# The first stage of a decoder layer on eight cores: others' tokens, value weights and first projections in another order

## The edit

- The two halves of the first weights (query, keys) are two loads with a semaphore each. The others' tokens are loaded right behind them, then the value weights of group 0 in two pairs, with the rotary tables between the pairs.
- VectorE takes the others' means, roots and low parts right behind the low parts of the first weights. The low parts of the value weights come after: chunks 0 and 1 behind the others' chain, 2 and 3 behind the rotary tables.
- The first query and keys, and the values of tiles 0 and 1 for chunks 0 and 1, are asked by turns: first all matmuls that need only high parts of the weights, then those with their low parts. The others' keys come ahead of most values, and values of chunks 2 and 3 come last for all tiles.
- The root of the variance in this stage is no longer a bit trick with three Newton steps on VectorE, but a Sqrt on ScalarE, a reciprocal and one Newton step. ScalarE loads the Sqrt table first and the Exp table later.
- The warm-up matmuls read a tile of zeros instead of the identity, and the filler before the first query is 6 matmuls instead of 9.
- GpSimd starts with head 1's weights after the low parts of the value weights, not after the diagonal. Each chunk of group 1's value weights is loaded once its chunk of group 0 is done, instead of once all four are.

The rest of the diff renumbers a semaphore's counts and moves helper functions.

```diff
-FIRST_WAIT = 9
+FIRST_WAIT = 6
-NEWTON = [1.0]
-for _ in range(3):
-    NEWTON.insert(0, float(np.cbrt(-NEWTON[0] / 2)))
-RSQRT_SEED = float(0x5F3759DF) + float(np.log2(-NEWTON[0])) * 2 ** 23 - 2.0 ** 31
...
+        zeros = swap[:, 0:P]
...
                     sp.dma_start(wo_raw[:, u % 2, :], wo_in[u - 2]).then_inc(s_wo[u % 2], 16)
             def value_weights(g, c):
-                needs(sp, s_wv_lo, KC * (g - 1) + c + 1 if g > 1 else KC * g)
+                needs(sp, s_wv_lo, KC * (g - 1) + c + 1)
                 sp.dma_start(wv_raw[:, c, :], wv_in[g, :, c, :]).then_inc(s_wv[c], 16)
             def ffn_codes(d):
...
             tokens(0)
             tokens(1)
-            head_weights(0)
-            for c in range(KC):
-                value_weights(0, c)
+            sp.dma_start(wqk_raw[:, 0, 0, :], wqk_in[0, :, 0, :]).then_inc(s_first_in, 16)
+            sp.dma_start(wqk_raw[:, 0, 1, :], wqk_in[0, :, 1, :]).then_inc(s_wqk[0], 16)
             tokens(2)
             tokens(3)
+            value_weights(0, 0)
+            value_weights(0, 1)
             sp.dma_start(rope_t[:, :, :], rope_in).then_inc(s_rope, 16)
+            value_weights(0, 2)
+            value_weights(0, 3)
             head_weights(1)
             sp.dma_start(mask[:, :], mask_in).then_inc(s_mask, 16)
             for c in range(KC):
...
                 pool.wait_ge(s_cinv, t + 1)
                 pool.tensor_scalar(xe[:, t, :], xe[:, t, :], cross_inv[:, t:t + 1], None, ALU.mult).then_inc(s_cnorm, 1)
-            pool.wait_ge(s_diag, TT)
+            pool.wait_ge(s_wv_lo, KC)
             lo_of_query_key_weights(1)
             for c in range(KC):
                 lo_of_value_weights(1, c)
...
                     needs(pe, s_vl, splits_before(g, t))
                 rows = slice(t * P, (t + 1) * P)
                 for c in chunks:
-                    if g == t == 0:
+                    if g == 0:
                         pe.wait_ge(s_wv_lo, c + 1)
                     last = product(bank[values_bank(g, t)][:, :], xT_hi[:, c, rows], xT_lo[:, c, rows],
                                    wv_hi[:, g % 2, c, :], wv_lo[:, g % 2, c, :], c == 0, c == KC - 1)
                 if KC - 1 in chunks:
                     last.then_inc(s_v, 1)
+            def first_values(c, of_lo):
+                pe.wait_ge(s_xt_lo, QT)
+                pe.wait_ge(s_wv_lo if of_lo else s_wv_hi, c + 1)
+                hi, lo = wv_hi[:, 0, c, :], wv_lo[:, 0, c, :]
+                for t in range(QT):
+                    dst, rows = bank[values_bank(0, t)][:, :], slice(t * P, (t + 1) * P)
+                    if of_lo:
+                        pe.matmul(dst, xT_hi[:, c, rows], lo, start=False, stop=False)
+                    else:
+                        pe.matmul(dst, xT_hi[:, c, rows], hi, start=c == 0, stop=False)
+                        pe.matmul(dst, xT_lo[:, c, rows], hi, start=False, stop=False)
+            def in_three_turns(dst, qk, tokens, x_parts, w_hi_done, w_lo_done):
+                parts = [(wh_hi[:, 0, qk, c * HD:(c + 1) * HD], wh_lo[:, 0, qk, c * HD:(c + 1) * HD],
+                          xT_hi[:, c, tokens], xT_lo[:, c, tokens]) for c in range(KC)]
+                pe.wait_ge(w_hi_done, 1)
+                pe.wait_ge(s_xt_hi, x_parts)
+                for c, (hi, lo, xhi, xlo) in enumerate(parts):
+                    pe.matmul(dst, hi, xhi, start=c == 0, stop=False)
+                pe.wait_ge(s_xt_lo, x_parts)
+                for c, (hi, lo, xhi, xlo) in enumerate(parts):
+                    pe.matmul(dst, hi, xlo, start=False, stop=False)
+                pe.wait_ge(w_lo_done, 1)
+                for c, (hi, lo, xhi, xlo) in enumerate(parts):
+                    last = pe.matmul(dst, lo, xhi, start=False, stop=c == KC - 1)
+                return last
             def first_query():
-                pe.wait_ge(s_first_lo, 1)
-                pe.wait_ge(s_xt_lo, QT)
-                for c in range(KC):
-                    cols = slice(c * HD, (c + 1) * HD)
-                    last = product(bank[Q_BANK][:, 0:Q], wh_hi[:, 0, 0, cols], wh_lo[:, 0, 0, cols],
-                                   xT_hi[:, c, 0:Q], xT_lo[:, c, 0:Q], c == 0, c == KC - 1)
-                last.then_inc(s_proj[0], 1)
+                in_three_turns(bank[Q_BANK][:, 0:Q], 0, slice(0, Q), QT, s_first_hi, s_first_lo).then_inc(s_proj[0], 1)
             def first_keys(others):
-                pe.wait_ge(s_wqk_lo, 1)
-                pe.wait_ge(s_xt_lo, (QT, TT)[others])
                 tokens = slice(Q, S) if others else slice(0, Q)
-                for c in range(KC):
-                    cols = slice(c * HD, (c + 1) * HD)
-                    last = product(bank[K_BANK][:, tokens], wh_hi[:, 0, 1, cols], wh_lo[:, 0, 1, cols],
-                                   xT_hi[:, c, tokens], xT_lo[:, c, tokens], c == 0, c == KC - 1)
+                last = in_three_turns(bank[K_BANK][:, tokens], 1, tokens, (QT, TT)[others], s_wqk_hi, s_wqk_lo)
                 if others:
                     last.then_inc(s_proj[1], 1)
...
                     last = pe.transpose(bank[TURNED_BANKS[c]][:, t * P:(t + 1) * P], xe[:, t, c * P:(c + 1) * P], ident[:, :])
                 last.then_inc(s_ct, 1)
-            def keep_clock(count, dst):
+            def keep_clock(count, dst, src=ident[:, :]):
                 for _ in range(count):
-                    pe.matmul(bank[dst][:, 0:P], ident[:, :], ident[:, :], start=True, stop=True)
+                    pe.matmul(bank[dst][:, 0:P], src, src, start=True, stop=True)
+            pe.wait_ge(s_zeros, 1)
+            keep_clock(WARM_UP, SA_BANK, zeros)
             pe.wait_ge(s_const, 2)
-            keep_clock(WARM_UP, SA_BANK)
             transpose_x(0)
             transpose_x(1)
             keep_clock(FIRST_WAIT, O_BANK + 1)
             first_query()
             first_keys(False)
-            values(0, 0)
-            values(0, 1, range(1))
             transpose_x(2)
             transpose_x(3)
-            values(0, 1, range(1, KC))
+            first_values(0, False)
+            first_values(1, False)
+            first_keys(True)
             rows_of_roots()
-            first_keys(True)
-            values(0, 2)
-            values(0, 3)
+            first_values(0, True)
+            first_values(1, True)
+            for t in range(QT, TT):
+                values(0, t, range(2))
+            for t in range(TT):
+                values(0, t, range(2, KC))
             for s in range(H - 1):
                 scores(s)
...
                 act.activation(xe[:, t, :], bank[CROSS[t]][:, :], ACT.Exp, bias=cross_neg[:, t:t + 1],
                                accum_out=cross_sum[:, t:t + 1]).then_inc(s_cexp, 1)
+            def deviations(tiles, count):
+                n = slice(tiles[0], tiles[-1] + 1)
+                act.wait_ge(s_var, count)
+                act.activation(ln_std[:, n], ln_mv[:, n, 1], ACT.Sqrt, bias=scaled_eps[:, :], scale=ROOT_SCALE).then_inc(s_std, 1)
+            def load_table(function):
+                act.wait_ge(s_const, 4)
+                act.activation(ln_std[:, TT:TT + 1], scaled_eps[:, :], function)
+            load_table(ACT.Sqrt)
+            deviations(range(QT), 1)
             hi_of_x(0)
             hi_of_x(1)
+            act.wait_ge(s_first_in, 16)
+            copy(wh_hi[:, 0, 0, :], wqk_raw[:, 0, 0, :], s_first_hi)
             act.wait_ge(s_wqk[0], 16)
-            copy(wh_hi[:, 0, 0, :], wqk_raw[:, 0, 0, :], s_first_hi)
             copy(wh_hi[:, 0, 1, :], wqk_raw[:, 0, 1, :], s_wqk_hi)
-            for c in range(KC):
-                hi_of_value_weights(0, c)
-            copy_values(0, 0)
+            deviations(range(QT, TT), 2)
+            hi_of_value_weights(0, 0)
             hi_of_x(2)
             hi_of_x(3)
+            for c in range(1, KC):
+                hi_of_value_weights(0, c)
             hi_of_query_key_weights(1)
+            load_table(ACT.Exp)
             hi_of_value_weights(1, 0)
             hi_of_value_weights(1, 1)
-            copy_values(0, 1)
+            copy_values(0, 0)
             hi_of_qk(0, 0)
             hi_of_qk(0, 1)
+            copy_values(0, 1)
             hi_of_value_weights(1, 2)
             hi_of_value_weights(1, 3)
             copy_values(0, 2)
...
                 dve.wait_ge(s_ce, t + 1)
                 dve.tensor_reduce(cross_neg[:, t:t + 1], bank[CROSS[t]][:, :], AX.X, ALU.max, negate=True).then_inc(s_cmax, 1)
-            def means_of(tiles):
+            def means_of(tiles, count):
                 for t in tiles:
                     dve.wait_ge(s_x[t], 16)
                     moments = norm_moments(t)
-                norm_mean(tiles, moments)
+                in_turn(moments)
+                for t in tiles:
+                    last = dve.bn_aggr(ln_mv[:, t, :], ln_stats[:, t, 0:1, :].rearrange("p a s -> p (a s)"))
+                last.then_inc(s_var, 1)
+                dve.wait_ge(s_var, count)
```

(96 more changed lines are left out.)

## The program it belongs to

```python
x = x + attention(layernorm(x), Wq, Wk, Wv, Wo)          # 16 heads of 128, rotary, causal
x = x + cross(layernorm(x), ctx, Wq, bq, Wk, bk)         # mixes the 512 columns by a softmax over them
x = x + ffn(layernorm(x), gate, up, down)                # 4-bit weights, hidden 4096, tanh gelu

def layernorm(x, eps=1e-5):
    return (x - mean(x)) / sqrt(var(x) + eps)
```

## Where the time went without the edit

| what | value |
|---|---|
| times of three runs | 358.03, 380.55, 400.81 us (median 380.55) |
| the profiled execution: its own time | 357.83 us |
| the profiled execution: span of the slowest core | 355.8 us |
| spans of the eight cores | 354.8 to 355.8 us |
| granted TensorE clock, mean | 1.0 on seven cores, 0.999 on one |
| TensorE matmul busy | 348.5 us, 98% of the span |
| VectorE busy | 312.6 us, 88% |
| ScalarE busy | 201.1 us, 57% |
| GpSimd busy | 83.0 us, 23% |
| chain that ended last | PE 87%, DVE 6%, DMA 3%, issue 2%, others 2% |

### Its profile

The page is one execution under the profiler, slowest core; times in us unless marked ns, Lnnn a source line. Parts: engine busy times, 40 slices in busy tenths (PEclk is TensorE's granted clock), DMA queues, the critical chain, the costliest instruction groups (busy, mean ns, idle before and its releaser), DMA issues.

```text
span 355.8 us, 5990 instructions; the slowest of 8 cores (354.8 to 355.8 us)
## 1 busy us (share of the span) xinstructions
PE 348.5 (98%) x2142; PEld 306.6 (86%) x2142; DVE 312.6 (88%) x634; ACT 201.1 (57%) x351; POOL 83.0 (23%) x57
## 2 busy tenths in 40 slices
PE   8999999999999999999999999999999999999996
PEld 8778788888888888887777689989999999999995
DVE  5898989889898788887799797999999999999973
ACT  3347566765576655754776746544555554455530
POOL 0053455423553224430568300000000000000000
PEclk9999999999999999999999999999999999999999
DMA  6997634446424465114101000101010101100001
GB/s 173 303 245 151 201 98 123 71 132 135 117 68 135 112 166 143 55 37 113 47 5 61 1 2 0 59 31 31 29 32 29 32 29 46 40 34 1 2 0 59
DMA packets 13853, 28.04 MB, mean 79 GB/s; under 512 B 1664, under 2 KB 4480, under 8 KB 13824
## 3 DMA queue, kind: packets, MB, share of 16 engines
q1 hardware_dynamic: 13824, 27.66, 28.6%
HBM read 27.13 MB, written 0.52 MB: 78 GB/s over the span
## 4 chain that ended last, share of the span: by engine, by line
PE 87%; DVE 6%; DMA 3%; issue 2%; SPq 1%; ACT 1%; DVEq 0%
PE bank L449 22%; PE bank L450 22%; PE bank L451 22%; PE bank L536 3%; DMA wv_raw<-wv_in 3%; PE bank L583 2%; PE bank L711 2%; PE bank L564 2%; PE bank L565 2%; PE bank L567 2%; DVE w_f L1189 1%; PE bank L599 1%; PE bank L588 1%; PE bank L578 1%; PE bank L579 1%
## 5 line engine op out<-in xcount | busy, mean ns | idle before, releaser
L802 ACT ACTIVATE w_hi<-w_f 128x1024 fp32r<-128x1024 f32 x48 | 50.9, 1061 | 42.9 <-DVE w_f L1189 41.9
L450 PE MATMUL bank<-xT,w_hi 128*128 128x256 f32 x240 | 67.5, 281 | 0.0
L449 PE MATMUL bank<-xT,w_hi 128*128 128x256 f32 x240 | 67.5, 281 | 0.0
L451 PE MATMUL bank<-xT,w_lo 128*128 128x256 f32 x240 | 67.4, 281 | 0.0
L404 POOL TENSOR_TENSOR wh_lo<-wqk_raw,wh_hi 128x1024 fp32r<-128x1024 f32 x15 | 36.0, 2402 | 109.0 <-ACT wh_hi L802 90.8
L1198 DVE TENSOR_TENSOR w_lo<-w_f,w_hi 128x1024 fp32r<-128x1024 f32 x46 | 54.6, 1213 | 0.5 <-ACT w_hi L802 0.5
L449 PEld LDWEIGHTS bank<-xT,w_hi 128*128 128x128 f32 x240 | 45.3, 189 | 0.5
L450 PEld LDWEIGHTS bank<-xT,w_hi 128*128 128x128 f32 x240 | 45.2, 188 | 0.5
L451 PEld LDWEIGHTS bank<-xT,w_lo 128*128 128x128 f32 x240 | 45.4, 189 | 0.0
L449 PE MATMUL bank<-xT,wh_hi 128*128 128x256 f32 (+1 forms) x132 | 44.1, 334 | 0.5 <-DVE wh_lo L1072 0.3
L451 PE MATMUL bank<-xT,wh_lo 128*128 128x256 f32 (+1 forms) x132 | 44.2, 335 | 0.0
(11 more groups left out here) (153 smaller groups left out, 808.9 us busy)
## 6 DMA issues: line engine op xcount, KB each, us to landing
wqk_raw<-wqk_in SPq DMA_DIRECT2D x16, 512.0 KB, 3.7
wv_raw<-wv_in SPq DMA_DIRECT2D x16, 256.0 KB, 6.5
wo_raw<-wo_in SPq DMA_DIRECT2D x16, 256.0 KB, 4.4
scales_gu<-scales_gu_in SPq DMA_DIRECT2D x16, 256.0 KB, 3.2
packed<-codes_in SPq DMA_DIRECT2D x15, 192.0 KB, 5.9
x<-x_in SPq DMA_DIRECT2D x2, 256.0 KB, 3.0
x_others<-x_in SPq DMA_DIRECT2D x2, 256.0 KB, 9.5
rope_t<-rope_in SPq DMA_DIRECT2D x1, 512.0 KB, 9.9
```

Of the source, the lines that this page charges most:

```text
L449: pe.matmul(dst, hi, rhi, start=first, stop=False)
L450: pe.matmul(dst, hi, rlo, start=False, stop=False)
L451: return pe.matmul(dst, lo, rhi, start=False, stop=last)
L802: act.activation(dst, src, ACT.Copy).then_inc(done, 1)
```

## Expected

TensorE was taken to bound the first stage and the heads. A 1.0 us earlier start plus 0.5 us of idle time saved made 1.5 us, from 358.03 us to 356.5 us, range 354.3 to 358.8 us.

## On the chip

The edit hardly moved the run time (+0.27%).

| | median | lowest | runs |
|---|---|---|---|
| before | 357.75 us | 357.19 us | 10 |
| after | 358.88 us | 358.04 us | 10 |

The ratio of after to before is 1.0027, with a 95% interval of 1.0018 to 1.0035; that is about 1.0 us more. Within 2% it is "the same", but it is a measured slowdown, and the forecast was a small gain. The ratios here leave disturbed executions out, such as those of 380.55 and 400.81 us before and one of 374.94 us after, which the medians still count.

The account below looks back on a forecast made before the run.

Parts of the forecast that it names:

- the first query starts 1.0 us earlier: Start of the first stage on TensorE: no wait for low parts and a shorter filler, start near 8.6 us instead of 9.65.
- of 1.1 us in which TensorE stood idle between the first query and head 0's scores, 0.5 us would be saved: First stage on TensorE, 18.62 us with 17.5 us of work: transposes and others' keys stop waiting, saving 0.5 us of idle time.
- two new waits: First stage: 0.5 to 0.7 us between own keys and the others' transposes, about 0.4 us for chunk 1's high parts.
- the heads would carry the gain to the end: Behind the first stage: TensorE bounds the heads too, so the 1.5 us gain should reach the end.
- strongest way to the other side: Loads issued 2 us or more later, GpSimd later, VectorE waiting for codes in head 0: 360.5 us; no separate chance given.
- VectorE's last low part before the scores would move from 26.97 to about 25 us: End of the first stage on VectorE: last low part about 25 us instead of 26.97, so it doesn't take the end over.

## Review

### Why the prediction was wrong

**The main cause.** The forecast was 356.5 us, and 358.88 us was measured, against 357.75 us before. The cause of the slowdown is that the codes of the first feed-forward weights (the packed 4-bit values) land late and VectorE, which ran its work in program order (on core 5 the inverse sums, at 32.80 us, only behind the decoding held until 30.55 us), waits for them in head 0. The low parts of the value weights were put last; the loads of the next group's value weights wait for them; and behind those, in the same queue, stand head 2's weights and the codes. VectorE's wait was 0.66 us on the mean of the cores and up to 1.4 us, and all that lies behind head 0's first scores grew from 327.58 to 328.32 us. That is the whole growth of the mean span, as the two parts in front of the scores cancel (0.98 us less, 0.98 us more). With the codes of chunk 0 moved ahead of those loads, and nothing else, that part was 327.57 us and the kernel took 357.48 us, ratio 0.9992. The kernel before, with only those loads and all behind them held back by an added wait, took 358.87 us, ratio 1.0029; the change itself has 1.0027. With the codes alone held back, to the same 22 us, it was 0.9995. GpSimd's later start was not the cause: it began head 1's low parts at 20.3 to 22.3 us with the codes moved ahead, where before the change it was 19.2 to 19.9 us, and the slowdown was gone; with the loads held back it began at 19.1 to 20.0 us, and the slowdown was there.

**It is the whole train of loads, not the codes' own time of issue.** In the kernel before, with the loads of the next value weights and of head 2 just in front, the codes were issued at 16.5 to 19.1 us and took 7.4 to 9.4 us to land. Issued alone near 22 us, with those loads sent 6 to 9 us before, they landed in 2.6 to 4.8 us, in time. Issued near 22 us with 1.25 MB newly in front (two chunks of value weights of 256 KB, and 512 and 256 KB for head 2), they took 7.0 to 8.9 us, too late. No run shows how the loads in front hold the codes back, only that they landed later behind them.

**Step: "the first query starts 1.0 us earlier".** Right on the mean (10.16 to 9.18 us), but given as one number for all cores, read from core 3 alone, where the query started later than before (9.65 to 10.13 us). After the change it ran from 8.37 to 10.58 us, where it had been 9.65 to 10.54 us, and the metric takes the slowest core. On core 1 the second own tile of tokens came at 6.62 us; on cores 0 and 3 TensorE waited 1.02 and 1.36 us for the high part of the weights. With the codes moved ahead the slowest core still started at 10.35 us, which is one reason why that kernel is level with before and not ahead; the longer stage of the next step is the other.

**Step: of 1.1 us in which TensorE stood idle between the first query and head 0's scores, 0.5 us would be saved.** Wrong in sign. The 1.1 us were read from core 3, the slowest one and the one with the longest stage, 18.62 us, which is also the core that had started first. The work it counts is in the trace: on core 3 before, starts of the matmuls of 256 columns lie 0.115 to 0.120 us apart in the query and own keys (behind the first one, with 0.225 us), those of 512 columns mostly 0.23 to 0.24 us. But six of the eight cores had a stage of 17.3 us, which leaves next to no idle time to save. The prediction named two new waits, of 0.5 to 0.7 and of 0.4 us; these take back nearly all of the 1.1 us, so its own terms didn't give 0.5 us of saving. Both waits came on every core (0.30 to 0.41 and 0.40 to 0.41 us of idle time), and the stage became 18.54 us where it was 17.56 us on the mean. With the values of chunk 0 moved ahead of the others' transposes it was 17.80 us, so the waits were most of it. They took back what the earlier start had given.

**Step: the heads would carry the gain to the end.** This is the step that failed most: the forecast put no cost behind head 0's scores, and 0.74 us were lost there. The prediction named the right mechanism as its strongest way to the other side: loads 2 us or more later, and VectorE waiting for codes in head 0. It gave that way 360.5 us without a sum, which is too dear, and left it out of the forecast. VectorE asks for the codes 1.9 us after the start of head 0's scores. Before the change that was at 29.1 to 30.1 us, and the codes had landed at 23.9 to 27.3 us. After it they landed at 28.5 to 31.9 us, and VectorE had come to them at 28.8 to 31.1 us. The two cores without a wait are core 4, where they landed at 28.5 us, and core 3, which came to its scores late (28.58 us).

**Step: VectorE's last low part before the scores would move from 26.97 to about 25 us.** On core 4 it began at 24.80 us, on the slowest core at 27.07 us. In neither did it hold the scores back.

### What to carry to other kernels

Here, putting the low parts of two chunks late on one engine also put late every load that reuses their buffer, and, as the one queue issued its loads in program order, all that stood behind them: on core 5 the codes were issued at 22.69 us, not 17.26 us. Follow such a delay to the first instruction that is held for it, and to what stands behind that on the same engine; here it was VectorE's decoding, held for up to 1.40 us. Read the idle time of a stage on all cores before it is counted as a gain: here the slowest core took 18.62 us for the stage, and six of the eight took 17.3 us. Where the metric is the slowest core, a gain that hangs on when the first loads land is worth only what the unluckiest core gets; here the first query started at 8.37 us on one core and at 10.58 us on another.

### What the runs showed of the hardware

The first loads land unevenly from core to core, though within one kernel every core issues the same ones at the same times (the own tokens at 0.72 and 1.16 us, the first weights at 1.63 us, each to 0.01 us). The first half of the weights, issued at 1.6 us, landed after 4.4 to 7.8 us in the changed kernel; the whole of them took 5.4 to 6.2 us in the kernel before, where value weights and not the others' tokens stood behind. Loaded whole but with the others' tokens behind, they took 5.4 to 6.9 us in one kernel and 5.9 to 8.3 us in another; in the two other kernels with value weights behind, the longest was 6.65 us. So the spread was wider with the others' tokens behind, most of all in the second of these, and the halving alone doesn't explain it. Between 4 and 6 us core 3 moved this much before, and then after (the last three columns are the granted clock, the share of the DMA engines and GB/s):

```profile
4.00:6.00 2.00, 2.00 (x13) 2.00 (x12) 1.93 (x6) 0.00 (x0) 0.00 (x0) 1.00 0.68 173
```

```profile
4.00:6.00 2.00, 2.00 (x11) 2.00 (x11) 1.71 (x5) 0.29 (x1) 0.00 (x0) 1.00 0.89 95
```

On this core the DMA engines were busier (0.89 against 0.68) and moved less (95 against 173 GB/s). On the mean of the eight cores their share was the same (0.84 and 0.85), and they moved 213 GB/s before and 148 GB/s after; from 6 to 8 us it was 192 and 263 GB/s, so the bytes came later and were not lost. No run changed the place of the others' tokens and nothing else, so whether they are the cause stays open.

The load of the codes, moved ahead to be issued near 8 us, took 11.5 to 13.6 us to land: 3.9 MB were issued in front of it since the start, and only a part of them had landed by then. It was still in time, landed at 19.5 to 21.2 us where VectorE asked for it at 28.7 to 30.7 us, and that kernel took 357.48 us against 357.78 us: the early place in the queue had no cost that these times show. With the codes ahead, the first weights in one load and the values of chunk 0 asked earlier, all in one kernel, ScalarE on core 1 did wait 1.5 us for the value weights that the codes had overtaken, but on core 5 of the changed kernel it waited 1.64 us for them without that.
